# Two-layer graph network on one core: gated node updates in two parts, node sums turned by DMA, first picks ahead of the hidden gates

### Which function is being tuned?

```python
def gcn_conv(x, src, dst, W, b):            # s, d: the edges and one more loop per node
    norm = dinv[s] * dinv[d]
    return jax.ops.segment_sum((x @ W)[s] * norm[:, None], d, num_segments=n) + b
...
w = jax.nn.relu(edgefeats @ fnet_w1 + fnet_b1) @ fnet_w2 + fnet_b2
W = w.reshape(-1, nc, nc)
for _ in range(NREPEATS):                   # 2 rounds
    xj = hx[edge_src]
    m = jnp.einsum('ei,eio->eo', xj, W)
    agg = jax.ops.segment_sum(m, edge_dst, num_segments=n_nodes) * inv_deg[:, None]
    hx = _gru_cell(agg, hx, gru_w_ih, gru_w_hh, gru_b_ih, gru_b_hh)
...
gi = x @ w_ih.T + b_ih                      # _gru_cell(x, h, ...)
gh = h @ w_hh.T + b_hh
r = jax.nn.sigmoid(i_r + h_r); z = jax.nn.sigmoid(i_z + h_z)
n = jnp.tanh(i_n + r * h_n)
return (1.0 - z) * n + z * h
...
x = _layernorm(x + gcn(x)); x = _layernorm(x + messages(x))
```

### What does the change do?

- Node update in two parts, `HALVES` = tiles 0 to 15 and 16 to 24. VectorE and ScalarE work on one part's gates while the other's are on their way; the last layer norm and the store go by parts too.
- The sums in `acc` are turned by DMA into `turned` (128 partitions: 8 tiles x 16 features): tiles 0 to 19 once all chunks but the last five are added, the other five after the last. Then four products with a block-diagonal `wih` (128 x 384) replace the 25; two of them run among the last chunks.
- Each round's first `pick` comes ahead of the hidden gates; their biases are added by a two-row product into the same banks, where VectorE added them before.
- The first two key rows and hidden rows of GRU1 are loaded when GCN2's products are done, not after the table is ready. The one-hot keys of GRU2's first two chunks are made in GRU1's last two steps.
- The table is turned for GRU2 by halves, and split by halves.

```diff
+EARLY = 20
+EARLY_CHUNKS = CHUNKS - 5
+HALVES = ((0, 2 * GROUP), (2 * GROUP, NT))
...
+        wih_blocks = rings[:, ALL + GROUP * GATES:ALL + 2 * GROUP * GATES]
+        gate_bias = fresh_all[0:2, 0:GROUP * GATES]
...
 # DMA queue (sync)
+            def turn_nodes(g, t0, t1, done):
+                for t in range(t0, t1):
+                    at = t % GROUP * FEAT
+                    sp.dma_start(turned[at:at + FEAT, t // GROUP * P:(t // GROUP + 1) * P], acc[:, t * P:(t + 1) * P]).then_inc(done, 16)
+
             for k in range(GCN1, GRU2 + 1):
                 g = k - GRU1
+                if k == GRU1:
+                    with sp.If(general < 1):
+                        sp.wait_ge(gcn_done, 2 * len(GCN_BANKS))
+                        for c in range(2):
+                            load_keys(0, c, c)
+                        for c in range(2):
+                            load_hidden(0, c, c)
                 sp.wait_ge(table_ready, k)
...
-                        if g == 0:
-                            for c in range(2):
-                                load_keys(g, c, c)
-                                load_hidden(g, c, c)
...
+                        sp.wait_ge(added, EARLY_CHUNKS + g * CHUNKS)
+                        turn_nodes(g, 0, EARLY, early_turned)
...
+                    sp.wait_ge(node_free, g + 1)
+                    turn_nodes(g, EARLY, NT, late_turned)
...
 # ScalarE, GRU phases
                         if g == 0:
-                            for c in range(2):
-                                make_near_hot(0, c, c, c, 1)
-                                make_far_hot(0, c, c, c)
+                            make_near_hot(0, 0, 0, 0, 1)
+                            make_far_hot(0, 0, 0, 0)
+                        keep_turned(2 + g)
+                        if g == 0:
+                            make_near_hot(0, 1, 1, 1, 1)
+                            make_far_hot(0, 1, 1, 1)
                         copy_window(g, 0, 0)
+                        keep_gates(g)
...
                             if within(c, 2):
                                 make_near_hot(g, c + 2, s, (r + 2) % 4, n + (r + 2) // 4)
+                            elif g == 0:
+                                make_near_hot(1, c + 2 - CHUNKS, s, s, 1)
...
 # VectorE, end of a round
                         make_place(g, CHUNKS - 1, 1)
-                        for c, first in [(c, window_first(c)) for c in range(CHUNKS - 3, CHUNKS)]:
-                            add_placed(g, c, c % 2, first)
+                        firsts = [window_first(c) for c in range(CHUNKS - 3, CHUNKS)]
+                        add_placed(g, CHUNKS - 3, 1, firsts[0])
+                        link_fast(take_gates(g, 0))
+                        add_placed(g, CHUNKS - 2, 0, firsts[1])
+                        link_fast(take_gates(g, 1))
+                        add_placed(g, CHUNKS - 1, 1, firsts[2])
                         dve.wait_ge(added, (g + 1) * CHUNKS)
                         dve.nop().then_inc(node_free, 1)
...
+                    front, back = HALVES
+                    open_gates(*front)
+                    new_values(*front, 2 * g + 1)
+                    link(take_gates(g, 2))
+                    link(take_gates(g, 3))
+                    open_gates(*back)
                     if ph == GRU1:
                         dve.wait_ge(table_stored, 16 * ph)
+                        blend(table, *front, 2 * g + 1)
+                        dve.nop().then_inc(table_half, 1)
+                        new_values(*back, 2 * g + 2)
+                        link(split_nodes(*front))
+                        blend(table, *back, 2 * g + 2)
                         dve.nop().then_inc(table_ready, 1)
                     else:
+                        blend(y, *front, 2 * g + 1)
+                        new_values(*back, 2 * g + 2)
...
+                        centre(*front)
+                        blend(y, *back, 2 * g + 2)
...
+                        centre(*back)
+                        scale(z, *front, 3).then_inc(out_ready, 1)
+                        scale(z, *back, 4).then_inc(out_ready, 1)
...
 # TensorE
+            def hidden_gates(g):
+                pe.wait_ge(turned_kept, 2 + g)
+                pe.wait_ge(whh_in_place, 16 * 3)
                 for k, (t0, t1) in enumerate(GROUPS):
+                    n, w = (t1 - t0) * FEAT, (t1 - t0) * GATES
+                    b, c0 = HIDDEN_GATES[k]
+                    mm(bank[b][:, c0:c0 + w], ones[0:2, :], gate_bias[:, 0:w], start=True, stop=False)
+                    last = mm(bank[b][:, c0:c0 + w], turned[0:n, k * P:(k + 1) * P], whh_blocks[0:n, 0:w], start=False, stop=True)
+                last.then_inc(gates_done, 1)
+
+            def node_gates(k):
+                t0, t1 = GROUPS[k]
+                n, w = (t1 - t0) * FEAT, (t1 - t0) * GATES
+                mm(bank[4 + k][:, 0:w], turned[0:n, k * P:(k + 1) * P], wih_blocks[0:n, 0:w], start=True, stop=True).then_inc(node_sums, 1)
...
                         pe.wait_ge(parts_ready, g + 1)
                         pick(g, 0, 0, 0)
+                        hidden_gates(g)
                         pe.wait_ge(gates_kept, g + 1)
                         steps(pe, step)
                         place_slots(g, CHUNKS - 3, 1)
+                        pe.wait_ge(early_turned, 16 * EARLY * (g + 1))
+                        pe.wait_ge(picked_low, pairs_until(g, CHUNKS))
+                        node_gates(0)
+                        node_gates(1)
                         turn_slots(g, CHUNKS - 2, 0)
...
                 if ph >= GRU1:
-                    pe.wait_ge(node_free, g + 1)
-                    for b, t0, t1 in GATE_BANKS:
-                        for t in range(t0, t1):
-                            c0 = (t - t0) * GATES
-                            last = mm(bank[b][:, c0:c0 + GATES], acc[:, t * P:(t + 1) * P], wih[:, :], start=True, stop=True)
-                    last.then_inc(node_sums, 1)
+                    pe.wait_ge(late_turned, 16 * (NT - EARLY) * (g + 1))
+                    node_gates(2)
+                    node_gates(3)
```

More of the change, by code:

```diff
@@ L408, in _ @@
                             sp.dma_start(g_hidden, hidden_dram[:, ds(t * HIDDEN, HIDDEN)]).then_inc(g_hidden_in[g], 16)
+                        sp.wait_ge(node_free, g + 1)
+                        turn_nodes(g, 0, EARLY, early_turned)
                     sp.nop()
+                    sp.wait_ge(node_free, g + 1)
+                    turn_nodes(g, EARLY, NT, late_turned)
             sp.wait_ge(table_stored, 64)
-            sp.wait_ge(out_ready, 1)
-            sp.dma_start(out, y[:, :, :].rearrange("p t f -> p (t f)")).then_inc(out_stored, 16)
-            sp.wait_ge(out_stored, 16)
+            for h, (t0, t1) in enumerate(HALVES):
+                sp.wait_ge(out_ready, h + 1)
+                sp.dma_start(out[:, t0 * FEAT:t1 * FEAT], z[:, t0:t1, :].rearrange("p t f -> p (t f)")).then_inc(out_stored, 16)
+            sp.wait_ge(out_stored, 16 * len(HALVES))
         @block.gpsimd
@@ L509, in make_far_hot, with keep_gates @@
                 nc.scalar.activation(key_hot[s][:, EC:EC + w], key_far[1][:, 0:w], ACT.Relu, bias=ones[:, 0:1], scale=-1.0).then_inc(key_hot_ready, 1)
+            def keep_gates(g):
+                act.wait_ge(gates_done, g + 1)
+                for (b, c0), (t0, t1) in zip(HIDDEN_GATES, GROUPS):
+                    last = nc.scalar.activation(gate_h[:, t0:t1, :], bank[b][:, c0:c0 + (t1 - t0) * GATES]
+                                                .rearrange("p (t g) -> p t g", g=GATES), ACT.Copy)
+                last.then_inc(gates_kept, 1)
             for ph in range(DEG, GRU2 + 1):
                 g = ph - GRU1
[L513 to L520, removed]
                 with act.If(general < 1):
@@ L559, in _ @@
                 if ph >= GRU1:
[L560 to L563, removed]
+                    for h, (t0, t1) in enumerate(HALVES):
+                        act.wait_ge(rz_in, 2 * g + h + 1)
+                        nc.scalar.activation(gate_i[:, t0:t1, 0:32], gate_i[:, t0:t1, 0:32], ACT.Sigmoid).then_inc(rz_out, 1)
+                        act.wait_ge(n_in, 2 * g + h + 1)
+                        nc.scalar.activation(gate_n[:, t0:t1, 0:16], gate_n[:, t0:t1, 0:16], ACT.Tanh).then_inc(n_out, 1)
                 if ph in ROOTS:
-                    act.wait_ge(sqrt_in, ROOTS.index(ph) + 1)
-                    nc.scalar.activation(var[:, :, :], var[:, :, :], ACT.Sqrt).then_inc(sqrt_out, 1)
+                    turn = ROOTS.index(ph)
+                    for h, (t0, t1) in enumerate(HALVES if ph == GRU2 else ((0, NT),)):
+                        act.wait_ge(sqrt_in, turn + h + 1)
+                        nc.scalar.activation(var[:, t0:t1, :], var[:, t0:t1, :], ACT.Sqrt).then_inc(sqrt_out, 1)
         @block.vector
@@ L738, in pick_low, with split @@
```

(116 more changed lines are left out.)

56 lines of the change are left out of this document (30 added, 26 removed).

### What does the profiler show before the change?

The page is one execution under the profiler, slowest core; times in us unless marked ns, Lnnn a source line. Parts: engine busy times, 40 slices in busy tenths (PEclk is TensorE's granted clock), DMA queues, the critical chain, the costliest instruction groups (busy, mean ns, idle before and its releaser), DMA issues.

```text
span 1162.0 us, 53126 instructions
## 1 busy us (share of the span) xinstructions
PE 1010.1 (87%) x20018; PEld 906.6 (78%) x20019; DVE 1009.1 (87%) x1638; ACT 834.8 (72%) x1342; POOL 579.1 (50%) x614
## 2 busy tenths in 40 slices
PE   2788888866589999999999997699999999999974
PEld 1555565556488999999999986599999999999964
DVE  8899999964579999999999993699999999999973
ACT  0667676630188988888888884398888888888851
POOL 0000000000277777777777760477777777777740
PEclk9999999977899999999999996699999999999995
DMA  2222222220223333343333321243333333333310
GB/s 69 72 92 89 92 88 86 92 88 17 82 60 90 83 86 87 78 95 78 91 83 78 95 60 28 56 94 87 90 83 78 93 81 86 87 78 95 79 15 8
DMA packets 73318, 89.14 MB, mean 77 GB/s; under 512 B 17177, under 2 KB 57761, under 8 KB 73249
## 3 DMA queue, kind: packets, MB, share of 16 engines
q1 hardware_dynamic: 53728, 83.14, 24.2%
q0 software_dynamic: 19520, 5.04, 5.9%
HBM read 73.51 MB, written 14.60 MB: 76 GB/s over the span
## 4 chain that ended last, share of the span: by engine, by line
PE 60%; DVE 4%; ACT 3%; issue 3%; DVEq 0%; ACTq 0%
PE psum L1023 40%; PE psum L1041 7%; PE psum L1057 4%; PE psum L1071 2%; PE psum L1168 2%; PE psum L1080 1%; PE psum L1046 1%; PE psum L1061 1%; ACT arena L509 1%; ACT arena L499 1%; DVE arena L733 1%; ACT arena L504 1%; DVE arena L738 1%; DVE arena L759 1%; PE psum L950 0%
## 5 line engine op out<-in xcount | busy, mean ns | idle before, releaser
L430 POOL DMA_INDIRECT arena<-table_dram,gidx x610 | 578.9, 949 | 540.6 <-DMA table_dram<-rings 355.3
L1023 PE MATMUL psum<-rings,arena 128*128 128x208 bf16 x6084 | 544.6, 250 | 11.2 <-ACT arena L509 8.2
L1023 PEld LDWEIGHTS psum<-rings,arena 128*128 128x128 bf16 x6084 | 518.0, 98 | 26.3 <-issue 15.5
L733 DVE TENSOR_TENSOR arena<-psum,arena 128x416 f32<-128x416 f32 (+1 forms) x550 | 272.7, 549 | 23.3 <-PE psum L1023 21.3
L738 DVE TENSOR_REDUCE arena<-arena 128x128 f32<-128x1664 f32 (+1 forms) x116 | 237.4, 2047 | 4.0
L457 ACT ACTIVATE arena<-psum 128x416 f32 x272 | 146.7, 539 | 62.7 <-ACT arena L457 39.5
L759 DVE TENSOR_TENSOR arena<-arena,psum 128x1344 f32<-128x1344 f32 x116 | 180.3, 1554 | 10.1 <-ACT psum L473 5.0
L503 ACT ACTIVATE arena<-arena,ones 128x1024 bf16<-128x1024 f16 (+1 forms) x116 | 142.4, 1228 | 14.0 <-PE psum L1023 1.7
L499 ACT ACTIVATE arena<-arena,keys 128x1024 f16<-128x1024 f16 (+1 forms) x116 | 141.1, 1216 | 5.6 <-issue 5.3
L509 ACT ACTIVATE arena<-arena,ones 128x1024 bf16<-128x1024 f16 (+1 forms) x116 | 141.7, 1222 | 0.3
L504 ACT ACTIVATE arena<-arena,keys 128x1024 f16<-128x1024 f16 (+1 forms) x116 | 140.6, 1212 | 0.0
(11 more groups left out here) (154 smaller groups left out, 893.1 us busy)
## 6 DMA issues: line engine op xcount, KB each, us to landing
arena<-hidden_dram SPq DMA_DIRECT2D x116, 224.0 KB
arena<-keys_dram SPq DMA_DIRECT2D x86, 288.0 KB
hidden_dram<-fresh SPq DMA_DIRECT2D x68, 192.0 KB, 1.9
arena<-table_dram,gidx POOLq DMA_INDIRECT x610
arena<-keys_dram SPq DMA_DIRECT2D x30, 256.0 KB
edges_sb<-in_edge_t SPq DMA_DIRECT2D x68, 78.0 KB
table_dram<-rings SPq DMA_DIRECT2D x4, 200.0 KB, 1.9
fresh<-in_dst SPq DMA_DIRECT2D x1, 408.0 KB
```

The source lines that it names most:

```text
L430: pool.indirect_dma_start(out=xsrc[c % 4][:, j, :], out_offset=None, in_=rows[ph], in_offset=bass.IndirectOffsetOnAxis(ap=gidx[:, t:t + 1] ...
L733: nc.vector.tensor_tensor(picked[:, j:j + m, :, :], pick_bank[j // 2][:, 0:m * LOWS * FEAT].rearrange("p (j b f) -> p j f b", j=m, f=FEAT) ...
L1023: last = mm(pick_bank[j // 2][:, at:at + (t1 - t0) * FEAT], key_hot[s][:, a * EC + j * P:a * EC + (j + 1) * P], parts[:, k, t0:t1, :], sta ...
```

### What were the times without the change?

| what | value |
|---|---|
| median of three runs | 1163.3 us |
| profiled execution: its time / its span | 1163.76 us / 1162.0 us |
| PE, DVE, ACT, POOL busy | 87%, 87%, 72%, 50% |
| mean granted TensorE clock | 0.948 of full speed |
| granted clock at 718 to 730, 739 to 744 and 1136 to 1148 us | 0.50, 0.50, 0.50 |
| granted clock at 311 to 316, 321 to 324 and 324 to 328 us | 0.61, 0.50, 0.86 |
| granted clock at 744 to 749 us | 0.90 |
| chain that ended last, pick products (L1023) / block sums (L1168) | 40% / 2% of the span |
| store of the hidden rows, issue to landing (median of 68) | 1.9 us |

### What happened to the run time?

Run time went down by 0.68%.

The changed kernel took 1154.22 us (median of 8 runs, 1151.83 to 1159.04) against 1162.49 us for the kernel before: ratio 0.9932, 95% interval 0.9915 to 0.9948. That is 8.3 us faster, about half of the 16 us forecast, and 0.2 us outside the range of 1141 to 1154 us. The profiled execution took 1155.98 us, its span 1154.1 us, the mean granted clock 0.955.

What follows compares the result with a forecast made beforehand. TensorE was taken to bound the unchanged chunk loop, with gains only where one engine works at a time: end 7, between the rounds 5, ahead of the first 4, sum 16 us. Predicted 1147 us, range 1141 to 1154.

Steps and rivals of the forecast that it cites:

- 13 forecast: Work behind each round's last add: 7 us at the end plus the table store 6 us earlier.
- They were to give 3 us: Round heads: 4 us kept ahead of the first round, while between the rounds 6 us sooner counted as only 5.
- The end, 7 us: Behind the last sum of the last round: a shorter chain lets the output store leave near 1152.5, 7 us gained.
- estimate 4: Behind the last sum: five transfers take about 4 us, from 1.9 us to landing and 0.4 us per issue.
- estimate 1.5: Behind the last sum, after the five transfers: two block products take about 1.5 us.
- the forecast's 1152.5: End of the kernel: output store leaves near 1152.5 instead of 1159.66, vector steps summed at their halves' sizes.
- The table store 6 us sooner: Between the rounds: the same shortening brings the table store from 736.37 to about 730, 6 us earlier.
- The head of GRU1, 4 of 10 us kept: Ahead of the first round: first pick 10 us sooner; doubled hidden gates and their copy hold the second, 4 kept.
- its twin between the rounds: Ahead of GRU2: first pick near 732, doubled gates before the second return part; 5 us counted for the whole boundary.
- forecast 311.7: Ahead of the first round: first pick starts near 311.7 instead of 321.58, with rows loaded at the convolution's end.
- The rival: Both tails stall on late transfers, half-clock gates (about 9 us) hold second picks: about 1168 us; slower by over 0.2%: 0.03.

### Why was the prediction wrong, and where it was right?

The main cause of the gain is the node step, the work behind a round's last added chunk. The way from that add to the table store fell from 18.62 to 12.88 us, and from the last add to the output store from 23.73 to 16.56 us: 12.9 us, of 13 forecast. With this step alone (old round heads put back) the kernel took 1154.58 us, ratio to before 0.993; with the new round heads alone 1163.33 us, ratio 1.0014. The main cause of the missing half is the round heads, the stretches from the second convolution's end, or from the table store, to the first window sum of a round. They were to give 3 us and cost 1.3. In the profiled execution, the stretches from the first sum to the last add, forecast as unchanged, cost another 2.5 us.

- *The end, 7 us.* Right: 7.2 us, partly by luck. Five turns, two block products and half of the gates stand where 10.90 us of products and a serial chain stood. Two terms were too small: the turns held the products until 4.9 us after the last add (estimate 4, with 0.4 us per issue where a turn took 0.6), and the products took 2.24 us (estimate 1.5). The vector steps behind them took 9.4 us where the forecast's 1152.5 leaves about 11, and that made up for it.
- *The table store 6 us sooner.* Right as a length (5.7 us from the last add), wrong as a point in time: the store came only 2.85 us sooner. It was taken for granted that the two early block products run in idle time. In GRU2 they did. In GRU1 the early turns stood in the DMA queue behind a key row that waits for ScalarE (issued at 697.40; the turns start at 697.77 and take 13.92 us to issue). TensorE waited 1.63 us, and the way from the last window sum to the last add grew from 7.78 to 9.93 us. With six turns issued ahead of that key row it was 7.32 us, and the time 1151.58 us. Yet three other kernels with the changed kernel's order of turns waited 0.17 us at most, so this loss is not shown to be a fixed price of the order.
- *The head of GRU1, 4 of 10 us kept.* This is the step that failed, with its twin between the rounds, where 1 us was to be given back: that the hidden gates, doubled by their bias products and put between the first and the second pick (a pick is one chunk's one-hot products), would take back only 6 of the 10 us by which the first pick came sooner. They took back 9.2 of 10.1. The first pick did come sooner (312.58, forecast 311.7; before 321.58), by 10.1 us counted from the convolution's end. But of these only 0.9 were left at the first window sum, and in GRU2 the first pick came 6.1 us sooner after the table store and the first window sum 2.2 us later. The forecast took 6 us off in GRU1 for gates and copy and nothing for the picks. The products of hidden gates and biases took 5.65 us, their copy and the restart 1.4 us, and the two picks 6.26 and 6.46 us, 2.1 us more than the 10.63 us in which the old order ran both in one piece: 9.2 us together. In the old order the gates stood ahead of the picks, where in GRU1 TensorE waited for the keys anyway. With the bias products left out (the result lacks those biases) the gates took 2.47 us and the time was 1145.62 us. With the gates ahead of the first pick, biases on VectorE and keys early, the two heads took 8.3 us less than in the changed kernel and the time was 1150.48 us.
- *The clock.* The rival spoke of half clock for the doubled gates (about 9 us) and the forecast counted nothing for the clock of the picks; it came the other way round. Behind the first pick the eight products ran at full clock, 5.65 us, where four took 4.80 us at half clock before. In GRU1 TensorE stood 1.45 us between the gates and the second pick, and the windows of the changed kernel show the granted clock fall (start:end, length, PE busy, granted clock, DMA share, GB/s):

```profile
321.00:326.00 5.00, 3.55 (x14) 1.00 0.09 7
326.00:331.00 5.00, 5.00 (x40) 0.66 0.06 7
331.00:336.00 5.00, 5.00 (x117) 1.00 0.25 57
```

  Part of the second pick ran at 1.2 GHz: 6.46 us instead of 4.81, the pick's time at full clock. This is not fixed by the order: without the bias products, behind an equal stop, it took 4.81 us, and with the same heads and the old node step it took 4.81 us in GRU1 and 6.20 us in GRU2. The Trainium skill, page "TensorE: Matmul & The Clock Gate", section "What's actually happening", says that the gate follows how busy the array has recently been. The rows agree for the first pick, in front of which TensorE had stood idle for all but 2.2 of 10.9 us (granted 0.50 at 312 to 316 us); why equal stops of 1.45 us were followed by different clocks they do not tell.
- *The rival told of* (both second picks held by doubled gates and turns late, 1168 us) named both mechanisms, and both appeared, but they cost less than the node steps gained: the gates ran at full clock, and the turns were late in one round, by 1.63 us.
- *The sum in the profiled executions:* heads +0.9 and -2.2, first sum to last add -2.7 in GRU1 and +0.2 in GRU2, node steps +5.7 and +7.2: 9.2 us. The phases before were 1.1 us slower, which leaves 8.1 at the output store. So of the 16 us forecast, 4.3 are missing in the heads, 2.5 in the chunk loops and their ends, and 1.1 in the phases ahead of the heads, whose cause was not looked for; these are single executions. In GRU2 a loss of 1.9 us up to the last sum and a gain of 2.15 us behind it cancel: a stop of VectorE without a wait in the profile lies behind that sum before the change (4.42 us) and ahead of it after (1.85 us).

### What carries over to other kernels?

An operation brought forward is worth what the next one on its engine gains: follow the trace from the first pick to the second and to the first sum, and look for what was put between them. A serial step at the end of a phase, where one engine works at a time, is where halving and early issue paid here almost in full (12.9 of 13 us). Transfers start only when the waits that stand ahead of them in their queue have ended (here 697.77 us, 0.37 us after a key row's load that waited for ScalarE), so look at what stands ahead of them.

### What did the runs show of the hardware?

- A product with two rows to contract took as long as one with 128: 0.84 us each for 384 f32 columns (bias products L1050 and hidden gates L1051 of the changed kernel, from 318.84 us on; granted clock 1.00 at 321 to 326 us). So here a bias by product cost a whole product.
- Behind the end of the chunk loop in GRU2, TensorE stopped inside a pick, with no wait in the profile, for 3.25, 3.49 and 2.62 us in three kernels (old round heads put back; gates ahead of the first pick with keys early; bias products left out), and in none of the other four. The pick's remaining 48 products took 6.98 and 5.58 us in the first two, at a lower clock, and 4.28 us in the third. In each of the three stretches the instruction queue moved one packet, here in the DMA view of 1092 to 1098 us with the gates first:

```profile
q8 instruction: 1, 0.02, 1.0%
```

  The Trainium skill, page "Runtime: NRT & Kernel Launch", section "Instruction fetch mechanics", says that code streams in by blocks over an engine's own DMA queue, and that a branch out of the loaded blocks stalls. The packet fits that, but kernels without a stop moved such packets there too (one at 1092 to 1104 us with six turns issued sooner, and one with the new heads alone), and no run tested it, so the cause stays open. With the stop, GRU2's chunk loop took 380.36 and 380.05 us in the first two kernels and 373.86 in the changed one, so their shorter heads show only in part in their times.
- Twenty turns of 8 KB took 13.92 us to issue on one queue in GRU1 of the changed kernel, 0.59 us each as a rule and 1.51 at most; its 50 turns landed 1.7 us (median) after issue. The Trainium skill, page "DMA: Bandwidth & Descriptors", section "Anatomy of one DMA — SWDGE (gpsimd) path", gives about 2.0 us of fixed cost for a transfer on that path; these went another way, and the trace has 1.7.
